# Graph network on eight cores: attention exponentials of the last three items split over GpSimd, ScalarE and VectorE

### What is the reference?

```python
# layer 0: three GRU steps per graph
for i in range(3):
    m = einsum('bnd,de->bne', h, weight[i])
    aggr = einsum('bst,bsd->btd', A, m)
    h = gru_cell(aggr, h, w_ih, w_hh, b_ih, b_hh)
x = layernorm(x + h)
# layer 1: attention with 8 heads
h = (x @ proj_kernel + proj_bias).reshape(b, n, 8, 32)
lf = einsum('bnhc,hc->bnh', h, attn_fst)
ls = einsum('bnhc,hc->bnh', h, attn_snd)
logit = leaky_relu(lf[:, :, None, :] + ls[:, None, :, :], 0.2)
logit = where(G[..., None] == 1, logit, NEG_INF)
attn = softmax(logit, axis=2)
x = layernorm(x + einsum('bijh,bjhc->bihc', attn, h).reshape(b, n, 256))
# layer 2: one-head attention, softmax over axis 1, elu; layernorm
# layer 3: one-head attention, softmax over the last axis; layernorm
```

### Which lines change?

For the last three items, in layer 1, GpSimd adds the negated row maxima to the 128x512 logits, ScalarE takes one 512-wide exponential without bias or accumulator, and VectorE sums each row of 128 into `zsum1`. Two semaphores are new in these streams: `shifted_down` (GpSimd to ScalarE) and `whole_summed` (VectorE is done with the buffer). The task list of the scheduler gets the new tasks, and LEAN and SLOT_LEAN have new values, so that the orders of all engines are built anew for the whole kernel.

```diff
--- before.py
+++ after.py
@@ -110,19 +110,20 @@
 SMALL_PRODUCT = 56
 IDLE_PRODUCT = 213
 IDENT_READY = 1600
+WHOLE_EXP = tuple(range(len(ITEMS) - 3, len(ITEMS)))
 
 LEAN = [
-    [(0, -963449), (36435, 348515), (-2501220, -726055), (-739604, -838443)],
...
+    [(0, -754446), (-149028, 11187), (-566452, -835634), (-199308, 262656)],
...
 ]
-SLOT_LEAN = [261886, -113433, -311979
...
+SLOT_LEAN = [154743, 255593, -5301, 4
...
 SLOT_TASKS = ("agg", "gates_h", "gates_u", "gates_r", "gates_z", "gates_rz", "gates_hn", "pre", "gru", "split", "turn")
 LOADS = (["wT_0", "wih_0", "wih_1", "wih_2", "xT_0", "vectors", "whh_0", "whh_1", "whh_2", "x_0", "adj_0", "xT_1", "x_1", "adj_1", "wT_1", "wT_2", "bias1"]
          + [f"{m}_{p}" for p in (2, 3) for m in ("xT", "x", "adj")] + ["p1T", "p2T", "p3T"]
@@ -335,10 +336,16 @@
                 task("act", part, cost(50, 107), me("pe"))
                 drain[b] = me("act")
             elif kind == "X" and layer == 1:
-                task("act", part, 478, me("pe"))
+                whole_exp = q in WHOLE_EXP
+                task("act", part, 478, me("pe"), *([att("dve", (1, "X", u - 2), 2)] if whole_exp and u >= 2 else []))
                 task("dve", part, 600, me("act"))
                 drain[b] = me("act")
-                task("act", name(1), 1172 + 4 * 93, me("dve"))
+                if whole_exp:
+                    task("pool", name(1), 1249, me("dve"))
+                    task("act", name(1), 524, me("pool", 1))
+                    task("dve", name(2), 600, me("act", 1))
+                else:
+                    task("act", name(1), 1172 + 4 * 93, me("dve"))
             elif kind == "X":
                 task("act", part, cost(50, 107), me("pe"))
                 task("dve", part, cost(70, 135), me("act"))
@@ -351,7 +358,8 @@
                 task("act", part, 478 if layer == 1 else cost(50, 107), me("pe"))
                 drain[b] = me("act")
             elif layer == 1:
-                task("dve", part, 1520 if u < n - 1 else 1900 if n == 1 else 1790, me("pe"), *([of("pool", "more0", q)] if u else [of("act", "apply0", q)]))
+                task("dve", part, 1520 if u < n - 1 else 1900 if n == 1 else 1790, me("pe"), *([of("pool", "more0", q)] if u else [of("act", "apply0", q)]),
+                     *([att("dve", (1, "X", 2 * u + i), 2, lag=0) for i in range(2)] if q in WHOLE_EXP else []))
                 drain[b] = of("dve", *part, lag=LAT - 900 if u < n - 1 else LAT - 1175)
                 if u == n - 1:
                     task("pool", part, 1600 + more, me("dve"))
@@ -591,6 +599,7 @@
 
         att_filled, xT_hi_ready, parts_ready, mtop_ready, summed, prob_ready = (
             sems(n, NSTR) for n in ("att_filled", "xT_hi_ready", "parts_ready", "mtop_ready", "summed", "prob_ready"))
+        shifted_down, whole_summed = ({STREAM[q]: sem(f"{n}_{STREAM[q]}") for q in WHOLE_EXP} for n in ("shifted_down", "whole_summed"))
         exp_ready, less_ready, y0_ready, added, normed, stored = (
             sems(n, NSTR) for n in ("exp_ready", "less_ready", "y0_ready", "added", "normed", "stored"))
         att_drained = [sems(f"att_drained_{s}", len(banks[s])) for s in range(NSTR)]
@@ -620,6 +629,10 @@
 
         def at(q, layer, kind, u=0):
             return POS[ITEMS[q][2]][layer, kind, u]
+
+        def nth_whole(q, u):
+
+            return sum(2 * ITEMS[o][2] for o in earlier(q) if o in WHOLE_EXP) + u + 1
 
         def norm(q, i):
 
@@ -781,7 +794,12 @@
             def attend(q, j, phase):
                 n = ITEMS[q][2]
                 layer, kind, u = CONTENT[n][j]
-                if kind == "P":
+                if kind == "X":
+                    s = STREAM[q]
+                    pool.wait_ge(mtop_ready[s], nth(q, u, graphs=2, each=2))
+                    e = prob[s][u % 2]
+                    pool.tensor_tensor(e[:], e[:], mtop[s][u % 2][:].unsqueeze(2).to_broadcast([P, HU, P]), ALU.add).then_inc(shifted_down[s], 1)
+                elif kind == "P":
                     cut_terms(q, layer)
                 elif phase == 1 and layer == 1:
                     less_one(q)
@@ -1109,9 +1127,15 @@
                 if kind == "X" and phase == 0:
 
                     w = HU if layer == 1 else n
+                    if q in WHOLE_EXP and layer == 1 and u >= 2:
+                        act.wait_ge(whole_summed[s], nth_whole(q, u - 2))
                     e = flat(prob[s][u % 2][:, 0:w, :])
                     act.activation(e, bank[:, 0:w * P], ACT.Prelu, alpha=SLOPE).then_inc(drained(q, j)[0], 1)
-                if kind == "X" and phase == 1 and layer == 1:
+                if kind == "X" and phase == 1 and layer == 1 and q in WHOLE_EXP:
+                    act.wait_ge(shifted_down[s], nth_whole(q, u))
+                    e = whole(prob[s][u % 2])
+                    act.activation(e, e, ACT.Exp).then_inc(prob_ready[s], 1)
+                elif kind == "X" and phase == 1 and layer == 1:
                     act.wait_ge(mtop_ready[s], nth(q, u, graphs=2, each=2))
                     for h in range(HU):
                         e = prob[s][u % 2][:, h, :]
@@ -1326,7 +1350,12 @@
                     w = HU if layer == 1 else n
                     dve.wait_ge(*taken)
                     dve.tensor_reduce(mtop[s][u % 2][:, 0:w], prob[s][u % 2][:, 0:w, :], AX.X, ALU.max, negate=True).then_inc(mtop_ready[s], 1)
-                if kind == "X" and phase == 2:
+                if kind == "X" and phase == 2 and layer == 1:
+
+                    dve.wait_ge(prob_ready[s], nth(q, u, graphs=2, each=1))
+                    sums = zsum1[s][:, u // 2, HU * (u % 2):HU * (u % 2 + 1)]
+                    dve.tensor_reduce(sums, prob[s][u % 2][:], AX.X, ALU.add).then_inc(whole_summed[s], 1)
+                elif kind == "X" and phase == 2:
 
                     dve.wait_ge(summed[s], nth(q, layer - 2, each=2))
                     settle(dve.reciprocal(rz[s][:, 0:n], zsum[s][:, 0:n]))
@@ -1338,6 +1367,8 @@
                     dve.wait_ge(att_filled[s], filled(q, j))
                     dve.tensor_copy(below[s][:, u, :], bank[:, 0:D]).then_inc(taken[0], 1)
                 if kind == "A" and layer == 1:
+                    if q in WHOLE_EXP:
+                        dve.wait_ge(whole_summed[s], nth_whole(q, 2 * u + 1))
                     settle(dve.reciprocal(rz[s][:], zsum1[s][:, u, :]))
                     dve.wait_ge(att_filled[s], filled(q, j))
                     dve.tensor_tensor(y[s][:, u].rearrange("p (h c) -> p h c", h=H), bank[:, 0:D].rearrange("p (h c) -> p h c", h=H),
```

More of the change, by code:

```diff
@@ L112 @@
 IDENT_READY = 1600
+WHOLE_EXP = tuple(range(len(ITEMS) - 3, len(ITEMS)))
 LEAN = [
[9 rows of a table removed]
[9 rows of a table added]
 ]
-SLOT_LEAN = [261886, -113433, -311979, -625116, -982257, -984510, -1074313, -16669, -196919, -319649, -2533808, 267121, 425745, -1073255, -2503466, -2154327, -47121, -845711, -2212801, -255664, -532907, -368818, -2148403, -2496523]
+SLOT_LEAN = [154743, 255593, -5301, 45366, -197202, -220574, -214424, -567066, -797151, -1025207, 118522, 186054, -472862, -6704, -6076, -820579, -885829, -805061, -1541599, -2080888, -530218, -726214, 29519, -937068]
 SLOT_TASKS = ("agg", "gates_h", "gates_u", "gates_r", "gates_z", "gates_rz", "gates_hn", "pre", "gru", "split", "turn")
```

### What does the profiler show before the change?

One profiled execution on the slowest core, in us unless ns is written; L12 is line 12 of the kernel. 1 busy time (PEld: TensorE's weight loads), 2 busy tenths in 40 slices (PEclk: granted clock), 3 DMA queues, 4 the chain that ended last, 5 costly groups with the idle time before them and its releaser, 6 DMA issues.

```text
span 413.5 us, 10043 instructions; the slowest of 8 cores (410.3 to 413.5 us)
## 1 busy us (share of the span) xinstructions
PE 402.7 (97%) x3688; PEld 381.0 (92%) x3688; DVE 266.4 (64%) x676; ACT 273.0 (66%) x792; POOL 179.7 (43%) x425
## 2 busy tenths in 40 slices
PE   7999999999999999999999999999999999999993
PEld 6999999999899999989999999999999898989992
DVE  3786634575675647597745677774755568859873
ACT  2353444455889556564898685676647889999873
POOL 2041324443334373368343273645564123635755
PEclk9999999999999999999999999999999999999998
DMA  7940000022000000022000000000000000000002
GB/s 181 249 144 2 0 2 2 0 66 65 2 3 0 2 2 2 0 66 67 25 27 2 2 2 1 2 2 0 28 28 2 2 2 0 2 3 2 3 2 101
DMA packets 6815, 11.26 MB, mean 27 GB/s; under 512 B 880, under 2 KB 2288, under 8 KB 6768
## 3 DMA queue, kind: packets, MB, share of 16 engines
q1 hardware_dynamic: 6768, 10.63, 9.2%
HBM read 8.53 MB, written 2.10 MB: 26 GB/s over the span
## 4 chain that ended last, share of the span: by engine, by line
PE 88%; DMA 4%; DVE 3%; SPq 3%; issue 1%; POOL 0%; POOLq 0%; ACT 0%; DVEq 0%
PE gates_rz L800 11%; PE gates_rz L802 10%; PE gates_rz L801 10%; PE gates_ih L800 6%; PE gates_ih L802 5%; PE gates_ih L801 5%; PE node_bank L876 5%; PE node_bank L858 4%; DMA adj_in<-in_adj 4%; PE att_bank L1013 3%; PE att_bank L1038 3%; PE att_bank L800 3%; PE node_bank L928 3%; PE att_bank L801 2%; PE att_bank L802 2%; PE att_bank L960 2%
## 5 line engine op out<-in xcount | busy, mean ns | idle before, releaser
L720 POOL TENSOR_TENSOR hn<-h_feat,tr 128x256 f32<-128x256 f32 x48 | 37.0, 772 | 88.7 <-ACT tr L1089 88.3
L800 PE MATMUL gates_rz<-h_hi,whh_hi 128*128 128x256 f32 x192 | 58.0, 302 | 0.0
L800 PE MATMUL gates_rz<-u_hi,wc_hi 128*128 128x256 f32 x192 | 56.7, 295 | 0.0
L801 PE MATMUL gates_rz<-h_lo,whh_hi 128*128 128x256 f32 x192 | 53.8, 280 | 0.0
L802 PE MATMUL gates_rz<-u_hi,wc_lo 128*128 128x256 f32 x192 | 53.7, 280 | 0.0
L802 PE MATMUL gates_rz<-h_hi,whh_lo 128*128 128x256 f32 x192 | 53.7, 280 | 0.0
L801 PE MATMUL gates_rz<-u_lo,wc_hi 128*128 128x256 f32 x192 | 53.7, 279 | 0.0
L1118 ACT ACTIVATE prob<-prob,mtop 128x128 f32<-128x128 f32 x128 | 49.6, 397 | 2.3 <-DVE mtop L1328 2.3
L1262 DVE SCALAR_TENSOR_TENSOR hn<-tr,hn 128x256 f32<-128x256 f32 x48 | 22.3, 464 | 39.8 <-ACT hn L1084 39.7
L1078 ACT ACTIVATE tr<-gates_rz,half_b 128x256 f32<-128x256 f32 x48 | 22.7, 473 | 36.6 <-PE gates_rz L802 36.4
L1328 DVE TENSOR_REDUCE mtop<-prob 128x4 f32<-128x512 f32 (+2 forms) x50 | 28.1, 570 | 19.4 <-ACT prob L1113 19.4
(11 more groups left out here) (243 smaller groups left out, 1329.0 us busy)
## 6 DMA issues: line engine op xcount, KB each, us to landing
h_feat<-in_xT SPq DMA_DIRECT2D x8, 256.0 KB, 4.4
x_in<-in_x SPq DMA_DIRECT2D x8, 256.0 KB, 5.8
out<-result SPq DMA_DIRECT2D x7, 256.0 KB, 2.1
adj_in<-in_adj SPq DMA_DIRECT2D x8, 128.0 KB, 6.2
y<-in_wT SPq DMA_DIRECT2D x2, 256.0 KB, 6.8
xn<-in_wih SPq DMA_DIRECT2D x2, 256.0 KB, 4.9
y<-in_whh SPq DMA_DIRECT2D x2, 256.0 KB, 7.3
below<-in_wih SPq DMA_DIRECT2D x1, 256.0 KB, 3.8
```

The source lines that it names most:

```text
L720: pool.tensor_tensor(dd[c][:], h_feat[r][:, c, :], nn[c][:], ALU.subtract).then_inc(d_ready[c], 1)
L800: pe.matmul(o, w_hi, x_hi, start=start, stop=False, skip_group_check=True)
L801: pe.matmul(o, w_hi, x_lo, start=False, stop=False, skip_group_check=True)
```

### What were the times without the change?

| quantity | value |
|---|---|
| time, median of 3 runs | 415.14 us (414.73 to 415.74) |
| profiled execution: its time | 415.32 us |
| profiled execution: span of the slowest core | 413.5 us (all cores 410.3 to 413.5) |
| granted TensorE clock, mean over the span | 0.995 to 0.997 |
| PE busy | 402.7 us (97%), filler products included |
| PE weight loads busy | 381.0 us (92%) |
| ScalarE (ACT) busy | 273.0 us (66%) |
| VectorE (DVE) busy | 266.4 us (64%) |
| GpSimd (POOL) busy | 179.7 us (43%) |

### What was expected?

The prediction took ScalarE to bound the kernel between 336 and 400 us: 415.1 us, less 4.0 for relieving it, plus 0.7 for longer group chains, gave 411.8 us, range 408.8 to 416.0.

### Did it help?

The edit hardly moved the run time (+0.37%).

The changed kernel takes 416.49 us (median of 20 runs) against 414.8 for the kernel before (20 runs): ratio 1.0037, 95% interval 1.0027 to 1.0047. It is slower by 0.4%; 411.8 us was forecast.

What follows compares the result with a forecast made beforehand.

Steps and rivals of the forecast that it cites:

- the gain at the end: Between 336 and 400 us: the stretch needs 60 us if VectorE can be filled to 90%, a gain of 4.
- The sum of the prediction: Whole kernel: 415.1 - 4.0 + 0.7 = 411.8 us.
- worst case: GpSimd and VectorE become the queue, rebuilt orders cost the first 336 us a microsecond or two: about 417 us; slower 0.20.
- ScalarE sets the pace, TensorE does not, because part of its time is filler: Between 336 and 400 us: ScalarE is busy 47.7 of the first 50 us and 59.6 of all 64.
- 8.6 us off ScalarE bring 4 us back: Eight changed groups, taken to lie in 336 to 400 us, each free 1.08 us of ScalarE; 4 us is gained.
- The price of the added work: Last groups: sums add 4.6 us on VectorE, additions 12 us on GpSimd; only 0.7 us charged, for longer chains.
- the longer chain: Each changed group: 1.5 + 0.5 and one more hand-over against 1.55, about 0.6 us longer; 0.7 charged in all.
- fill up to 90%: Between 336 and 400 us: VectorE's 54 us of work fit in 60 us if it can be filled to 90%.
- The estimate for GpSimd itself: Eight changed groups: each addition is twice the 256-wide one of 0.77, so 1.5 us, 12 us in all.
- The added sums: Eight changed groups: one VectorE sum each, 0.57 us, so 4.6 us in all.
- The 0.57 of the prediction: Length in us of each added VectorE sum, taken as equal to the maximum over 512.

### Why was the prediction wrong?

The forecast was 3.3 us faster, and the kernel became 1.7 us slower. About 1.8 us of the miss (0.44% of the time) are the early fall of TensorE's clock. With the clock up, the changed kernel is level with the one before, and the rest is the gain at the end that did not come.

**The main cause of the slower time is TensorE's clock, early in the kernel.** The rebuilt orders put 28 small products of the last weight panels, 16 or 2 columns wide, between 68 and 72.3 us. In the profiled execution three of eight cores then lost their clock. On the slowest of them it is 0.52 from 72 to 74 us and 0.62 from 74 to 76, a loss of 1.7 us. In 20 executions 57 of 160 cores have a mean clock below 0.9935, and one of them is the slowest core in 17. The time is that of the slowest of eight cores, so one is enough. With these products made 128 columns wide, and nothing else changed, no core of 80 lay below 0.9935, and the kernel took 414.07 us against 414.3 for the kernel before on that chip (ratio 0.9993, 0.9983 to 1.0003, instead of 1.0037). With the narrow products on the same chip, in a kernel with the same order and without the row sums on VectorE, it was 416.24 us, and 31 of 72 cores lay below 0.9935. The sum of the prediction put the first 336 us at nothing, with no row of that part. It allowed a microsecond or two there only in its worst case.

The Trainium skill, TensorE: Matmul & The Clock Gate, section "What's actually happening", says that the gate follows how busy the array has been, with levels of 1.2 and 2.4 GHz. The two levels agree with this trace (clock 1.00, and 0.52 in a stretch almost wholly at the lower level). The busy share of the profile is no measure of it here: TensorE and its weight loads are busy for the full 2.00 us of each stretch around the fall.

**The step "ScalarE sets the pace, TensorE does not, because part of its time is filler" failed.** Filler is the small products on the identity that the program puts where its scheduler expects a gap on TensorE. They are in TensorE's queue and have to run. From the last GRU output to the end (the end stretch), 23.5 of TensorE's 59.5 busy microseconds are filler (310 products) in the changed kernel, and it waits only 0.4 us from 346 to 400. With half the filler this stretch fell from 65.5 to 63.65 us in the changed kernel and from 64.4 to 62.4 in the kernel before. While it is whole, relief elsewhere does not show: with the eight row sums left out, VectorE lost 3.2 us of work from 336 to 386 us, and the stretch stayed at 65.4.

The same filler is a rival cause for the 1.1 us by which the end got longer (64.4 to 65.5). It takes 21.2 us of that stretch in the kernel before and 23.5 in the changed one, 2.3 more, while TensorE's other work there is 36.4 and 36.0 us. With the filler halved it is 12.5 to 12.7 against 14.0. No run gave both kernels the same filler, so how much of the longer end is the added work and how much is the program's own filler stays open.

**The step "8.6 us off ScalarE bring 4 us back" was mis-sized.** From 336 to 386 us ScalarE is busy 39.9 us instead of 47.7, but that stretch also lost nine instructions that the new orders put elsewhere. The exponentials' own lines hold ScalarE 8.0 us less over the whole kernel (52.5 before, 39.5 + 5.0 after), which is near the 8.6. The busy time of the whole engine fell by only 5.3 us (273.0 to 267.7). In the kernel before with half the filler, ScalarE's four exponentials were replaced by one wide and one small, 6.2 us less busy time with nothing added elsewhere. That took 1.8 us off the end stretch. So a ScalarE that is busy 97% of the time from 338 to 382 us did not set the pace alone. The 1.8 us may be too low for its full worth, since TensorE waits only 0.8 to 1.0 us from 346 to 400 there, with 12.5 us of filler left.

**The price of the added work was too low.** The prediction charged 0.7 us for the longer chain and let VectorE fill up to 90% for free. With half the filler, the end stretch of the changed kernel falls by 1.45 us without the sums on VectorE, and by 1.05 us with GpSimd's addition cut to a quarter. Taken alone these two sum to 2.5 us, against 1.8 us of relief. That has the sign of the 1.2 us by which the changed kernel is behind at the end with half the filler, but the parts come from different orders and need not add up. With the whole filler the sums cost 0.1 us at most.

The estimate for GpSimd itself was too high: 1.5 us for an addition, and 1.12 measured. What was left out is that it holds VectorE up. From the changed kernel's timeline:

```profile
371.01 2.04 POOL L801 TENSOR_TENSOR prob<-prob,mtop 128x512 f32<-128x512 f32 x2
...
372.08 1.25 DVE L1379 TENSOR_TENSOR y<-y,y 128x256 f32<-128x256 f32 x1
```

VectorE's addition of two SBUF tensors takes 1.25 us beside two of GpSimd's here and 0.61 beside another pair, against 0.42 alone; in the kernel before none of the 16 took over 0.43. The row sums and maxima beside the same additions keep their 0.67. The Trainium skill, SBUF — State Buffer, section "Who interferes with whom", has this as its rule: a VectorE instruction with two SBUF inputs contends with a GpSimd instruction that reads SBUF, and `tensor_reduce` does not. The trace agrees on both. How much of the 1.05 us is this and how much the length of GpSimd's own step was not separated.

**What held.** The added sums do load VectorE about as thought: they take 5.2 us, 0.67 each. The 0.57 of the prediction is a mean over three shapes of the maximum; over 512 elements alone it takes 0.68 in the kernel before:

```profile
L1328 DVE TENSOR_REDUCE mtop<-prob 128x4 f32<-128x512 f32 x10 | 6.7, 676 | 1.5 <-ACT prob L1113 1.5
```

The worst case of about 417 us came close to the measured 416.49, in part by luck. It had a loss of a microsecond or two in the first part through the orders, and that came, through the clock, which it did not name. It had GpSimd and VectorE as the new queue, and with the whole filler that does not show.

**What the orders are worth.** With the exponentials on three engines but the old order, the end stretch was 70.65 us. With the new orders and the old exponentials it was 70.0. The kernel before has 64.4 and the changed one 65.5. But both hybrids have 28.7 us of filler in that stretch, 7.4 more than the kernel before, and TensorE waits 0.4 and 0.9 us there from 346 to 400. So they do not show which of the two halves fails without the other, only that the order and the filler computed from it cannot be read as a detail of the change. The new orders also gave something: the cores whose clock did not fall reach the last GRU output 0.9 us earlier than before, which nearly makes up for the 1.1 us at the end. That is why the kernel without the clock's fall comes out even.

Open: why the same 28 products, between 43.6 and 48.8 us in the kernel before, left the clock up. On one chip no core of 128 had a mean clock below 0.994. The neighbours differ (in the changed kernel 16 products of 128 columns run from 65.5 to 67.4 us, just ahead), but that was not tried by itself. A low mean clock alone does not point at these products: on another chip 51 of 64 cores of the kernel before lay below 0.9935. In the one trace of that order on that chip, the kernel before with half the filler at its end, the clock is 0.81 in 2 us stretches from 26 to 38 us on core 4, ahead of the products, and 1.00 from 40 us on.

### What carries over to other kernels?

An engine whose queue holds filler is not idle in disguise. Before crediting relief on another engine, see whether the filler leaves any wait, and cut it to test. Compare the filler of both kernels as well, for a program that computes it from its own costs can lengthen a stretch by it. When a change rebuilds the order of the whole kernel, look for runs of products with few columns: here 28 of them kept TensorE busy in the profile and the clock still fell behind them, on some cores only, and the slowest core decides. Widening them to 128 columns cost no time here. An engine that is busy 97% of the time need not be worth its relief; measure the relief alone, with the work left out, before moving that work to an engine that is itself 78% busy.

### What was not expected of the hardware?

- TensorE's clock fell to the lower level with the engine and its weight loads busy 2.00 of 2.00 us, behind 28 products of 2 to 16 columns. With 128 columns, at the same pace (16 products in 1.95 us instead of 1.89), none of 80 cores had a mean clock below 0.9935.
- Of cores running the same program, some lose their clock and others do not: a mean below 0.9935 on 57 of 160 cores of the changed kernel, and on 31 of 72 of the same order without the row sums.
- A product of 128x128 weights with 2 columns takes as long a slot as one with 128 columns, 0.11 us: 16 of them take 1.70 us from the first start to the start of the next product, either way.
- One VectorE addition of two SBUF tensors took 1.25 us instead of 0.42 beside two additions on GpSimd.
